# Moving small work between engines in a staged token tower: means to ScalarE, maxima to columns and TensorE, one more product to GpSimd

**Trace summary.** One profiled execution on the slowest core, in us unless ns is written; L12 is line 12 of the kernel. 1 busy time (PEld: TensorE's weight loads), 2 busy tenths in 40 slices (PEclk: granted clock), 3 DMA queues, 4 the chain that ended last, 5 costly groups with the idle time before them and its releaser, 6 DMA issues. The chain is left out here.

```text
span 1818.7 us, 26979 instructions
## 1 busy us (share of the span) xinstructions
PE 1503.0 (83%) x8174; PEld 900.6 (50%) x8174; DVE 1408.1 (77%) x2174; ACT 1024.8 (56%) x1877; POOL 528.2 (29%) x344
## 2 busy tenths in 40 slices
PE   0178888888888659999999999687877871999998
PEld 0146666666666424444444444233333330888887
DVE  6749999999999737777777777479999996445444
ACT  1357999888988522222222222189999994233332
POOL 4048878777877400000000000022222221000000
PEclk9989999999999879999999999899999996999999
DMA  3012323322222123333333333268888886788886
GB/s 119 2 50 67 106 101 106 106 94 101 95 103 99 70 93 132 134 137 129 138 138 138 138 138 127 98 219 300 300 301 302 300 302 245 259 324 316 306 315 245
DMA packets 107217, 308.92 MB, mean 170 GB/s; under 512 B 18848, under 2 KB 36775, under 8 KB 107047
## 3 DMA queue, kind: packets, MB, share of 16 engines
q1 hardware_dynamic: 84134, 274.85, 41.8%
q0 software_dynamic: 6144, 16.79, 3.2%
q10 hardware_dynamic: 16896, 16.78, 2.7%
HBM read 156.48 MB, written 151.88 MB: 170 GB/s over the span
## 5 line engine op out<-in xcount | busy, mean ns | idle before, releaser
L850 ACT ACTIVATE gu_up<-gu_ps 128x1024 f32<-128x1024 f32 x96 | 98.3, 1024 | 370.7 <-PE gu_ps L784 370.7
L782 PE MATMUL gu_ps<-xhi,ffn 128*128 (+1 forms) x768 | 291.7, 380 | 15.4 <-DVE xlo L890 15.4
L783 PE MATMUL gu_ps<-xlo,ffn 128*128 (+1 forms) x768 | 291.6, 380 | 0.0
L784 PE MATMUL gu_ps<-xhi,ffn 128*128 (+1 forms) x768 | 291.6, 380 | 0.0
L1241 PE MATMUL dn_ps<-ffn,dn_hi 128*128 128x256 f16 x768 | 210.9, 275 | 45.5 <-DVE dn_lo L1256 45.3
L782 PE MATMUL hd_ps<-xhi,ffn 128*128 (+1 forms) x384 | 147.4, 384 | 80.9 <-ACT hd_gate L1105 66.6
L1242 PE MATMUL dn_ps<-ffn,dn_hi 128*128 128x256 f16 x768 | 210.7, 274 | 0.0
L1243 PE MATMUL dn_ps<-ffn,dn_lo 128*128 128x256 f16 x768 | 210.6, 274 | 0.0
L1218 ACT ACTIVATE dn_int<-dn_prod,factor 128x3072 int16<-128x3072 f32 x32 | 91.3, 2855 | 191.8 <-DMA dn_prod<-prod_scratch 95.4
L1126 POOL TENSOR_SCALAR hd_sigq<-hd_sig 128x1024 uint16<-128x1024 f32 x96 | 101.1, 1053 | 245.6 <-DVE hd_gated L1144 216.1
L572 PE MATMUL ps_out<-wo,read 128*128 128x256 f32 x512 | 123.6, 396 | 39.3 <-POOL read L476 39.3
(11 more groups left out here) (171 smaller groups left out, 3346.2 us busy)
## 6 DMA issues: line engine op xcount, KB each, us to landing
up_scratch<-gu_up SPq DMA_DIRECT2D x96, 512.0 KB, 2.6
hd_up<-up_scratch SPq DMA_DIRECT2D x96, 512.0 KB, 4.0
prod_scratch<-hd_prod SPq DMA_DIRECT2D x96, 512.0 KB, 2.9
dn_prod<-prod_scratch SPq DMA_DIRECT2D x32, 1536.0 KB, 8.6
h_scratch<-h SPq DMA_DIRECT2D x32, 512.0 KB, 2.6
x2t_scratch<-x2t SPq DMA_DIRECT2D x32, 512.0 KB, 2.7
gu_xin<-x2t_scratch SPq DMA_DIRECT2D x32, 512.0 KB, 4.0
dn_res<-h_scratch SPq DMA_DIRECT2D x32, 512.0 KB, 4.1
```

The lines of the kernel that those rows point to most:

```text
L782: pe.matmul(ps[:, i * CH:(i + 1) * CH], wa, hi, start=(h == 0), stop=False)
L783: pe.matmul(ps[:, i * CH:(i + 1) * CH], wa, lo, start=False, stop=False)
L784: mm = pe.matmul(ps[:, i * CH:(i + 1) * CH], wb, hi, start=False, stop=(h == KH - 1))
```

**Starting point.**

| | before |
|---|---|
| time, median of 3 | 1819.44 us |
| the profiled execution's own time | 1820.55 us |
| its span | 1818.7 us |
| busy PE / DVE / ACT / POOL | 1503.0 / 1408.1 / 1024.8 / 528.2 us |
| `attend`: first to last product with sine, 31 steps | 136.6 to 626.8 us |
| VectorE: `ln_emb_mean`, 128x4, x32 | mean 785 ns |
| VectorE: maximum into `largest`, 128x1 | mean 125 ns |
| VectorE: `back_re`, 128x1024, x32 | mean 1225 ns |
| VectorE waits for the all-reduce: sx / sgu / sa / so | 10.0 / 1.9 / 6.6 / 11.2 us |
| loads that start `gate_up` (512 KB) / `down` (1536 KB), issue to landing | 4.0 / 8.6 us |

**Reference program.**

```python
emb = gene_emb[gene_ids] + expr_e + pos_emb            # expr_e: a small two-layer net of expr_values
h = (emb - mu) * rsqrt(var + 1e-12) * gamma + beta     # mean and variance over the row

x = layernorm(h)
v = x @ Wv.T
rotors = exp(1j * t * freqs)
memory = cumsum(v * rotors, axis=1)                    # over time, real and imaginary part
h = h + real(memory * conj(rotors)) @ Wo.T             # = re * cos + im * sin

x = act_qdq(layernorm(h))                              # scale = max|x| over the whole tensor / 32767
up, gate = act_qdq(x @ dq(w_up).T), act_qdq(x @ dq(w_gate).T)
gate = act_qdq(gate * u16(sigmoid(gate)))
out = h + act_qdq(gate * up) @ dq(w_down).T            # dq: weights rounded in blocks of 32
```

**Modification.**

1. In `attend`, the mean of the embedding's norm (128x4) is formed by ScalarE, not by VectorE.
2. In `attend`, the maximum of each chunk goes into a column of its own; the running maximum in each step is gone, and one reduce at the end takes its place.
3. In `attend`, the product of the memory's real part with cosine is formed by GpSimd, ahead of the one with sine, not by VectorE after its scans.
4. Everywhere, maxima over the partitions are taken by TensorE and VectorE: a transpose of the broadcast column puts all 128 values into every partition of PSUM, and a reduce takes the largest. GpSimd's all-reduces (six in all) are gone.

```diff
+def spread_columns(pe, ps, columns, width, ident):
+    for i in range(width):
+        mm = pe.transpose(ps[:, i * P:(i + 1) * P], columns[:, i:i + 1].to_broadcast([P, P]), ident[:, :])
+    return mm
...
@@ prepare, vector / gpsimd / tensor
             dve.wait_ge(wall_ready, 1)
+            link(dve.tensor_reduce(wall[:, :], psW[:, :].rearrange("p (m q) -> p m q", q=P), AX_X, ALU.max))
...
-            pool.wait_ge(dve_step, mark["wtop"])
-            pool.partition_all_reduce(wall[:, :], wtop[:, :], P, RMAX).then_inc(wall_ready, 1)
...
+            pe.wait_ge(dve_step, mark["wtop"])
+            spread_columns(pe, psW, wtop, 3, w.ident).then_inc(wall_ready, 1)
@@ attend, gpsimd
                     wait(pool, read_done, r.c)
+                    pool.tensor_tensor(back_re[:, :, :], memory[:, r.s2, 0, :, :],
+                                       w.cos[:, :, CH * r.s2:CH * (r.s2 + 1)], ALU.mult).then_inc(re_done, 1)
                     pool.tensor_tensor(back_im[:, :, :], memory[:, r.s2, 1, :, :],
                                        w.sin[:, :, CH * r.s2:CH * (r.s2 + 1)], ALU.mult).then_inc(im_done, 1)
@@ attend, scalar
                     act.wait_ge(ln_emb.total_done, TPC * (s.c + 1))
+                    wait(act, centred_done, TPC * s.c)
+                    act.activation(ln_emb.mean[:, :], ln_emb.total[:, :], ACT.Copy, scale=-1.0 / H)\
+                       .then_inc(ln_emb.mean_done, 1)
                     squared(ln_emb, s, 1, emb, ln_emb.total, H, 0)
@@ attend, vector
-                    wait(dve, largest_done, e.c)
...
-                    dve.tensor_reduce(chunk_max[:, :], x2t[...], AX_X, ALU.max,
+                    dve.tensor_reduce(chunk_max[:, bass.ds(e.c, 1)], x2t[...], AX_X, ALU.max,
...
-                if s:
-                    dve.wait_ge(ln_emb.total_done, TPC * (s.c + 1))
-                    dve.tensor_scalar(ln_emb.mean[:, :], ln_emb.total[:, :], -1.0 / H, None, ALU.mult)\
-                       .then_inc(ln_emb.mean_done, 1)
...
-                if e:
-                    dve.wait_ge(max_done, e.c + 1)
-                    dve.tensor_tensor(w.largest[:, 0:1], w.largest[:, 0:1], chunk_max[:, :], ALU.max)\
-                       .then_inc(largest_done, 1)
+                if e and not d:
+                    dve.wait_ge(max_done, NC)
+                    dve.tensor_reduce(w.largest[:, 0:1], chunk_max[:, :], AX_X, ALU.max).then_inc(largest_done, 1)
...
                     scan(c, 0, 1)
-                    dve.wait_ge(scan_done, 4 * (c.c + 1))
-                    wait(dve, read_done, c.c)
-                    dve.tensor_tensor(back_re[:, :, :], memory[:, c.s2, 0, :, :],
-                                      w.cos[:, :, CH * c.s2:CH * (c.s2 + 1)], ALU.mult).then_inc(re_done, 1)
@@ class Scales (used by gate_up, the search for the largest gate, hidden and down)
-    def reduce(self, pool):
-        pool.partition_all_reduce(self.every, self.largest, P, RMAX).then_inc(self.reduced, 1)
+    def reduce(self, pe):
+        spread_columns(pe, self.ps, self.largest, self.width, self.ident).then_inc(self.spread, 1)
...
-        dve.wait_ge(self.reduced, 1)
+        dve.wait_ge(self.spread, 1)
+        link(dve.tensor_reduce(self.all[:, :], self.ps[:, 0:self.width * P].rearrange("p (w q) -> p w q", q=P),
+                               AX_X, ALU.max))
```

More of the change, by code:

```diff
@@ L27 @@
 I32, I16, U16 = mybir.dt.int32, mybir.dt.int16, mybir.dt.uint16
-RMAX = bass.bass_isa.ReduceOp.max
 P = 128
@@ L156, in prepare @@
         wtop, wall, wpow, wfac = (sb(name, [P, 3], F32) for name in ("wtop", "wall", "wpow", "wfac"))
+        psW = ctx.enter_context(nc.psum_tensor("psW", [P, 3 * P], F32))
         whalf = [sb(f"whalf{m}", [P, 2, WW], F16) for m in range(3)]
@@ L417, in attend @@
         scaled = sb("scaled", [P, TPC])
-        chunk_max = sb("chunk_max", [P, 1])
+        chunk_max = sb("chunk_max", [P, NC])
         bank = [psum(f"bank{i}", CH) for i in range(2)]
@@ L659, in step @@
                 if e:
-                    wait(dve, largest_done, e.c)
                     dve.wait_ge(x2t_done, KH * (e.c + 1))
-                    dve.tensor_reduce(chunk_max[:, :], x2t[:, e.s2, :, :].rearrange("p h t -> p (h t)"), AX_X, ALU.max,
+                    dve.tensor_reduce(chunk_max[:, bass.ds(e.c, 1)], x2t[:, e.s2, :, :].rearrange("p h t -> p (h t)"), AX_X, ALU.max,
                                       apply_absolute_value=True).then_inc(max_done, 1)
@@ L733, with __init__ @@
 class Scales:
-    def __init__(self, w, name, sb, sem, column, width, real, scale, inv, products):
-        self.largest = w.largest[:, column:column + width]
+    def __init__(self, w, name, sb, sem, ps, column, width, real, scale, inv, products, extra=0):
+        self.largest, self.ident, self.ps = w.largest[:, column:column + width + extra], w.ident, ps
         self.real = None if real is None else w.factor[:, real:real + width]
@@ L744, in __init__ @@
         self.products = [(w.factor[:, dst:dst + 1], a, b) for dst, a, b in products]
-        self.every = sb(f"{name}_every", [P, width])[:, :]
-        self.reduced, self.done = sem(f"{name}_reduced"), sem(f"{name}_factors")
-        self.steps = 2 + (0 if real is None else 2) + len(products)
-    def reduce(self, pool):
-        pool.partition_all_reduce(self.every, self.largest, P, RMAX).then_inc(self.reduced, 1)
+        self.width, self.all = width + extra, sb(f"{name}_every", [P, width + extra])
+        self.every = self.all[:, 0:width]
+        self.spread, self.done = sem(f"{name}_spread"), sem(f"{name}_factors")
+        self.steps = 3 + (0 if real is None else 2) + len(products)
+    def reduce(self, pe):
+        spread_columns(pe, self.ps, self.largest, self.width, self.ident).then_inc(self.spread, 1)
     def compute(self, dve):
@@ L812, in gate_up @@
         f = w.factor
-        factors = Scales(w, "sx", sb, sem, 0, 1, None, X_SCALE, X_INV,
+        top = ctx.enter_context(nc.psum_tensor("gu_top", [P, P], F32))
+        factors = Scales(w, "sx", sb, sem, top, 0, 1, None, X_SCALE, X_INV,
                          [(G_REAL, f[:, X_SCALE:X_SCALE + 1], w.unscale[:, 0:1]),
@@ L816, in gate_up @@
         block = ctx.enter_context(nc.Block())
-        @block.gpsimd
-        def _(pool):
-            factors.reduce(pool)
         @block.sync
@@ L865, in step @@
                         split_products(pe, ps[u], w.ffn[1], xhi, xlo, m.c, u).then_inc(mm_done, 1)
+            factors.reduce(pe)
             run_steps(pe, step, OFFSETS, UNROLL, FIRST, LAST)
@@ L923, in sb, with _ @@
             return ctx.enter_context(nc.sbuf_tensor(name, shape, dt))
-        top, gate, real = sb("gt_top", [P, 1]), sb("gt_gate", [P, 1], I16), sb("gt_real", [P, 1])
+        gate, real = sb("gt_gate", [P, 1], I16), sb("gt_real", [P, 1])
         sig, sigq = sb("gt_sig", [P, 1]), sb("gt_sigq", [P, 1], U16)
-        top_ready, gate_done = sem("gt_top_ready"), sem("gt_gate_done")
+        gate_done = sem("gt_gate_done")
         sig_done, dve_step = sem("gt_sig_done"), sem("gt_step")
         f = w.factor
-        factors = Scales(w, "sgu", sb, sem, 1, 2, G_REAL, G_SCALE, G_INV, [])
+        factors = Scales(w, "sgu", sb, sem, ctx.enter_context(nc.psum_tensor("gt_tops", [P, 3 * P], F32)), 1, 2,
+                         G_REAL, G_SCALE, G_INV, [], extra=1)
+        top = factors.all[:, 2:3]
         block = ctx.enter_context(nc.Block())
[L933 to L936, removed]
+        @block.tensor
+        def _(pe):
+            factors.reduce(pe)
         @block.scalar
         def _(act):
-            act.wait_ge(top_ready, 1)
             factors.ready(act)
-            act.activation(gate[:, :], top[:, :], ACT.Copy, scale=f[:, G_INV:G_INV + 1]).then_inc(gate_done, 1)
+            act.activation(gate[:, :], top, ACT.Copy, scale=f[:, G_INV:G_INV + 1]).then_inc(gate_done, 1)
             act.wait_ge(gate_done, 1)
@@ L1068, in hidden @@
         f = w.factor
-        factors = Scales(w, "sa", sb, sem, 4, 1, A_REAL, A_SCALE, A_INV,
+        top = ctx.enter_context(nc.psum_tensor("hd_top", [P, P], F32))
+        factors = Scales(w, "sa", sb, sem, top, 4, 1, A_REAL, A_SCALE, A_INV,
                          [(O_REAL, f[:, A_SCALE:A_SCALE + 1], f[:, U_SCALE:U_SCALE + 1])])
@@ L1190, in down @@
         f = w.factor
-        factors = Scales(w, "so", sb, sem, 5, 1, O_REAL, O_SCALE, O_INV,
+        top = ctx.enter_context(nc.psum_tensor("dn_top", [P, P], F32))
+        factors = Scales(w, "so", sb, sem, top, 5, 1, O_REAL, O_SCALE, O_INV,
                          [(D_REAL, f[:, O_SCALE:O_SCALE + 1], w.unscale[:, 2:3])])
         block = ctx.enter_context(nc.Block())
-        @block.gpsimd
-        def _(pool):
-            factors.reduce(pool)
         @block.sync
@@ L1278, in tower @@
         w.unscale = sb(ctx, "unscale", [P, 3])
+        w.ident = sb(ctx, "ident", [P, P])
         w.ffn = [sb(ctx, f"ffn{m}", [P, 2, WW], F16) for m in range(3)]
@@ L1282, in tower @@
```

(1 more changed line is left out.)

**Effect.** Slower: a run takes 0.71% more time than it did.

The changed kernel takes 1829.48 us (median of 6 runs, 1826.83 to 1831.47) against 1816.49 us (6 runs, 1812.97 to 1820.43) of the kernel before: a ratio of 1.0071, with a 95% interval of 1.0053 to 1.0088. The difference is 0.7%: clear of the noise, yet inside the 2% within which two kernels count as equally fast. The forecast itself, 1850 us, stood only 1.7% above the 1819.44 us known then, so the chance of 0.90 that it gave to "slower" holds only without such a limit.

What follows compares the result with a forecast made beforehand. The prediction took a loop through four engines in `attend`, 15.8 us a step, as the bound: 1819.4 + 42 (GpSimd product) - 12 (all-reduces) = 1849, forecast as 1850 us, range 1836 to 1880; slower 0.90.

Steps and rivals of the forecast that it cites:

- The loop: In `attend`: one turn per step through GpSimd, ScalarE, VectorE's inverse and scans, 15.8 us, sets the step; nearly full VectorE doesn't.
- The price of the product: In `attend`'s loop: two GpSimd products take 4.85 us for 3.40, so +1.4 us a step and a step of 17.2 us.
- The forecast of +42 us for `attend`: In `attend`: the added GpSimd product lengthens 30 steps, +42 us in all.
- The gain from the all-reduces: At `gate_up`, `hidden` and `down`: shorter waits, less what loads hide, give back 12 us together.
- In `hidden`: Term for `hidden`: dropping its all-reduce gives back about 5 us.
- Ahead of `gate_up`: VectorE's wait of 10.0 us shrinks to 1 or 2, but the first load limits the gain to some 5 us.
- ahead of `down`: Dropping the all-reduce gives back only 2 us, because the load lands after 8.6 us.
- VectorE's load sets the step: Rival in `attend`: GpSimd's product hides, 2.1 us x 32 come off, about 1740 us; faster 0.05, same 0.05.
- a product costs GpSimd 3.4 us by itself, VectorE's centring getting ahead of GpSimd's beta sum: Rival in `attend`: the step grows by up to 3.5 us, time near 1910 us; no chance of its own given.

**Why the direction was right and the time was not.**

**Main cause.** The change is slower because it puts one more GpSimd product into the loop that sets the step of `attend`, the pipeline stage with 32 chunks. This costs 39 us; the removal of the all-reduces gives back 24, and the sum is +13. With that product alone moved from VectorE to GpSimd, the kernel before took 1855.97 us against 1816.93 (+39.0); with it put back, the changed kernel took 1790.88 us against 1829.48 (-38.6). The mean step went from 15.81 to 17.06 us, 1.25 us x 31 = 38.7 us. TensorE's granted clock is no rival: it was 0.945 in the profiled execution after and 0.968 before, but the six executions after show no link between clock and time (1826.83 us at 0.949, 1831.47 us at 0.963).

**The loop, right.** The prediction read a loop from the timeline: GpSimd's products, sum and beta sum, ScalarE's squares and root, VectorE's inverse, its four scans, then GpSimd again. It said that VectorE, nearly full (busy for 96.5 us between 400 and 500 us), isn't what has to be relieved. The trace after shows the same loop at 17.2 us, the number forecast for the step that was read, and VectorE busy for 86.5 of 100 us. The 2.1 us taken off VectorE in each step bought nothing: the kernels with and without the mean and the running maximum on VectorE stand 1.8 us apart, within their spread. Where the VectorE mean used to end with GpSimd's beta sum (785 ns on average for 128x4), the next small operation now does: `ln_ffn_shift`, also 128x4, has a median of 1952 ns against 150 before, and still 775 ns in the kernel with the mean on ScalarE and the product on VectorE.

**The price of the product, nearly right.** It was taken as 1.4 us a step, on the reading that 1.0 us of the sine product's 3.40 us was waiting for VectorE's cosine product. The sine product took 2.35 us in every kernel in which VectorE formed no product at its side, and 3.40 us in each where it did. The Trainium skill, in "SBUF — State Buffer", section "Who interferes with whom", says the same: "A DVE instruction with two SBUF inputs contends with a GpSimd instruction that reads SBUF"; the two durations agree with it. The forecast of +42 us for `attend` (1.4 in each of 30 steps; there are 31) was 3.3 us above the 38.7 measured. It put the two products at 4.85 us (two of 2.36 and a gap of 0.1, which is 4.82). The trace has 4.67 (402.03 to 406.70), since the second starts 2.31 us after the first, without a gap: 1.27 us more than the 3.40 of before. The first 30 steps indeed grew by 1.32 on average (15.86 to 17.18) and the last became 0.9 shorter.

**The gain from the all-reduces, wrong in size.** This is the step that failed: the sum had -12 us for the all-reduces, and outside `attend` the trace shows -28 us. Of the 20 us between the forecast sum of 1849 and the 1829.5 measured, this term makes 16 by the two traces, and 12 by the maxima moved alone (next sentence); `attend` makes 3 to 4. With all six maxima moved to TensorE and nothing else changed, the kernel before took 1792.69 us against 1816.93, -24.2 us. The prediction priced only the waits of other engines for an all-reduce, less what the loads behind them would hide. Part by part:

- Ahead of `attend` it had nothing and the trace shows 9.2 us. In the three kernels here that hold an all-reduce, wherever it is, GpSimd is idle for 6.8 to 6.9 us from 1.2 us on, right after a MODIFY_POOL_CONFIG; in the four without one it isn't. A single all-reduce put back into the changed kernel, in the last stage, brought the gap back (the iota at 8.08 us and not 1.25), put the start of `attend` 9.4 us later, as late as before, and took the whole from 1829.48 to 1845.65 us. The kernel before had shown the gap in its waits (GpSimd's own, and VectorE's for the same instruction), and the prediction left it out:

```profile
POOL pos_int L308 <- issue: 6.8, 1, 6.8
DVE time L184 <- POOL pos_int L308: 9.0, 1, 9.0
```

- The 6.8 us grow to 9.2, as I read it, because VectorE's early work slides into GpSimd's long sum and waits there:

```profile
12.93 4.54 POOL L316 TENSOR_TENSOR place<-place,b 128x2048 f32<-128x2048 f32 x1 [2.75 <-DMA place<-in_pos]
13.13 4.43 DVE L201 TENSOR_SCALAR keep<-expr 128x128 bf16<-128x128 f32 x1
```

  That is the timeline of the kernel before (start, duration). After the change the same VectorE operation stands at 6.37 us, ahead of that sum, and takes 0.23 us. That this makes up the difference of 2.4 us is read from these rows and was not tried alone.
- In `hidden` it had 5 us and the trace shows 8.3. The wait for the maximum itself hardly shrank (6.6 us to 5.7). What went is the way back: after an all-reduce the next ordinary instruction of GpSimd is late as well. Before, its configuration stands at 1184.3 us, its first rounding of a sigmoid at 1191.8, and VectorE waits 15.1 us for it. After, that wait is 7.3 us. The prediction counted the wait for the maximum and not the way back.
- Ahead of `gate_up` it had 5 us (measured 4.4), ahead of `down` 2 us (measured 4.0). The stretch from `gate_up` to the largest gate grew by 1.0 us and that within `hidden` by 0.2.
- 3.3 us inside `down` are open. The length of that stage varied by 5 us over the seven kernels measured, with and without all-reduces overlapping. Without these 3.3 the trace shows 24.7 us, close to the 24.2 us of the maxima moved alone.

The Trainium skill, in "GPSIMD Engine Reference", section "2.1 Instruction dispatch", has a cost of this kind: the first call to a freshly loaded kernel of GpSimd pays about 6 us, with no visible instruction in the profile. The gaps here, 6.8 us at the start, 7.5 in `hidden` and 7.7 ahead of `gate_up` (652.0 to 659.7), each from configuration to next instruction, are somewhat longer and likewise show no instruction. That they are such loads is an inference: the runs show that the gaps come and go with the all-reduce, not what GpSimd does in them.

**The rivals.** That VectorE's load sets the step, near 1740 us, is out: VectorE got idle time and the step grew. That a product costs GpSimd 3.4 us by itself, near 1910 us, is out: it costs 2.35. The same time was given for VectorE's centring getting ahead of GpSimd's beta sum; in the step read, the centring starts at 411.43 us, as that sum (409.14 to 411.49) ends, so it delayed nothing there. With the product formed by neither engine the step fell to 15.26 us, as ScalarE, with its wait for TensorE, then seems to set it. That is 1.8 us a step below the changed kernel and 0.55 below the kernel before. So the product on VectorE was not free either, though VectorE is not what limits the step: it costs the loop through the sine product, which it makes 1.05 us longer.

**What to carry to other kernels.**

Follow the loop that sets a pipeline's step from one instruction round to itself in the next step, and price a change by what it puts into that loop; the busiest engine need not be in it, and what is taken off it then only turns into idle time. When a change takes all of GpSimd's all-reduces out, look at its idle time after every configuration change, at the program's first microseconds too, and not only at who waits for the all-reduce. Of a change of several parts, measure each: here the maxima alone gave 24 us and were buried under a product that cost 39.

**What the hardware showed that I had not expected.**

- With one all-reduce of GpSimd, which itself takes 0.4 us, put back in the last stage of a program that had none, the whole took 16.2 us more. More than half of it (8.5 us at the start of `gate_up`) arises at the program's start, over 1,500 us before the all-reduce runs.
- VectorE and GpSimd hold each other up for whole instructions, whichever starts first: GpSimd's product takes 3.40 and not 2.35 us beside VectorE's product; VectorE's 128x4 operation takes 2.06 and not 0.15 us beside GpSimd's sum, and its 128x128 operation 4.43 and not 0.23 us. Not every pair does: VectorE's maximum of a chunk (a reduce of 128x1024) started 0.32 us after GpSimd's sum and took 1.22 us, its usual time:

```profile
409.84 2.36 POOL L476 TENSOR_TENSOR read<-back_re,back_im 128x1024 f32<-128x1024 f32 x1
410.16 1.22 DVE L662 TENSOR_REDUCE chunk_max<-x2t 128x1 f32<-128x1024 f32 x1
```
